# Filler products of the identity in TensorE's waits and loops of a token transformer

**Profile.** How to read it: one execution, slowest core, us unless ns; L and a number is a source line. 1 busy time by engine, 2 the same in 40 slices (tenths; PEclk the granted TensorE clock), 3 DMA queues, 4 the chain that set the end, 5 groups by cost and what they waited for, 6 DMA issues and landing times.

```text
span 1360.8 us, 33729 instructions; the slowest of 8 cores (1352.7 to 1360.8 us)
## 1 busy us (share of the span) xinstructions
PE 1016.5 (75%) x14105; PEld 665.7 (49%) x14105; DVE 924.0 (68%) x1693; ACT 683.1 (50%) x1118; POOL 572.5 (42%) x497
## 2 busy tenths in 40 slices
PE   5487878878887888778878866767667468494848
PEld 2155656756665667567656642322111125352724
DVE  4877677668767876786678768777767546727456
ACT  2456655656565656556556646556566342251311
POOL 2742356323545333563233238567787451141001
PEclk9568889988989998799889978877567755555558
DMA  5243222252213431222232343223231010000000
GB/s 155 61 127 85 63 82 64 64 139 74 72 41 86 116 106 42 77 63 73 56 82 65 85 108 104 74 65 80 74 81 31 19 42 0 1 1 0 1 0 8
DMA packets 81307, 87.29 MB, mean 64 GB/s; under 512 B 48562, under 2 KB 49890, under 8 KB 81156
## 3 DMA queue, kind: packets, MB, share of 16 engines
q1 hardware_dynamic: 81156, 85.14, 23.3%
HBM read 61.64 MB, written 10.89 MB: 53 GB/s over the span
## 4 chain that ended last, share of the span: by engine, by line
PE 43%; DVE 28%; ACT 11%; POOL 7%; issue 6%; DMA 4%; SPq 1%; ACTq 0%; DVEq 0%; POOLq 0%
PE bank L211 19%; PE bank L586 4%; DVE dev L902 4%; DVE spec L927 3%; DVE dev L894 3%; POOL rows L1150 3%; PE bank L1364 3%; POOL spec_y L1150 2%; DVE newton L873 2%; PE bank L474 2%; PE bank L531 2%; DVE newton L875 2%; DVE rows L947 2%; DMA scale<-rstd_dram 2%; ACT rows L793 2%
## 5 line engine op out<-in xcount | busy, mean ns | idle before, releaser
L1141 POOL TENSOR_TENSOR hidden<-dev,hidden 128x512 f16<-128x512 f32 x160 | 189.3, 1183 | 459.8 <-ACT hidden L746 459.8
L742 ACT ACTIVATE dev<-dev,shift,gain 128x512 f32<-128x512 f32 x160 | 130.4, 815 | 195.9 <-DVE dev L902 195.1
L731 ACT ACTIVATE squares<-dev 128x512 f32<-128x512 f32 x160 | 100.9, 631 | 154.3 <-DVE dev L894 153.1
L894 DVE TENSOR_SCALAR dev<-bank,bias 128x512 f32<-128x512 f32 x160 | 119.5, 747 | 86.3 <-PE bank L211 82.8
L902 DVE TENSOR_TENSOR dev<-dev,scale 128x512 f32<-128x512 f32 x160 | 142.6, 891 | 12.7 <-DMA scale<-rstd_dram 12.1
L211 PE MATMUL bank<-inv_y,half_inv 104*128 104x256 f16 x768 | 118.8, 294 | 12.9 <-DVE half_inv L884 12.9
L211 PE MATMUL bank<-hidden,conv_w 128*128 128x512 f16 x384 | 120.3, 427 | 0.8 <-DVE dev L894 0.8
L211 PEld LDWEIGHTS bank<-fwd_y,rows 128*128 128x128 f16 x1536 | 102.9, 167 | 6.0 <-issue 2.1
L211 PE MATMUL bank<-fwd_y,rows 128*128 128x52 f16 x1536 | 105.8, 222 | 0.0
L746 ACT ACTIVATE hidden<-dev 128x512 f16<-128x512 f32 x160 | 101.0, 631 | 5.1
L211 PEld LDWEIGHTS bank<-inv_y,half_inv 104*128 104x128 f16 x768 | 85.3, 149 | 33.7 <-DVE half_inv L884 20.3
(11 more groups left out here) (277 smaller groups left out, 2042.3 us busy)
## 6 DMA issues: line engine op xcount, KB each, us to landing
scale<-rstd_dram SPq DMA_DIRECT2D x160, 256.0 KB, 3.7
mix_w<-in_mix_w SPq DMA_DIRECT2D x16, 624.0 KB, 7.1
mix_w<-hidden SPq DMA_DIRECT2D x132, 64.0 KB, 2.0
rstd_dram<-rstd SPq DMA_DIRECT2D x160, 32.0 KB
spec_dram<-stage SPq DMA_DIRECT2D x32, 156.0 KB, 3.2
mixed_in<-spec_dram SPq DMA_DIRECT2D x16, 312.0 KB, 3.4
variants<-hidden SPq DMA_DIRECT2D x60, 64.0 KB, 2.1
hidden<-in_x SPq DMA_DIRECT2D x4, 192.0 KB, 2.6
```

The costliest lines, as they stand in the source:

```text
L731: act.activation(squares[:, (t % SQ) * CHUNK:(t % SQ + 1) * CHUNK], dev_chunk(g, t), ACT.Square).then_inc(s["square_ready"], 1)
L742: act.activation(chunk, chunk, ACT.Gelu if 1 <= P < LAYERS else ACT.Identity, bias=shift[:, P:P + 1], scale=gain[:, P:P + 1]).then_inc(s[" ...
L894: dve.tensor_scalar(dev_chunk(g, t), conv_bank(g, t)[:], 1 / W_SCALE, bias[:, P:P + 1], ALU.mult, ALU.add).then_inc(s["dev_ready"], 1)
L1141: pool.tensor_tensor(state[:, QCOLS + t * CHUNK:QCOLS + (t + 1) * CHUNK], dev_chunk(g, t), state[:, t * CHUNK:(t + 1) * CHUNK], ALU.subtra ...
```

**Timings so far.**

- time, median of 3 (lowest to highest): 1367.08 us (1367.01 to 1369.07)
- the profiled execution: 1362.61 us, span of its slowest core 1360.8 us
- PE / DVE / ACT / POOL busy: 75% / 68% / 50% / 42% of the span
- granted TensorE clock, by core: 0.788 to 0.82, core 6 (shown): 0.788
- PEclk in 40 slices: `9568889988989998799889978877567755555558`
- PE busy in 40 slices: `5487878878887888778878866767667468494848`

**Reference program.**

```python
h = _L0_tok_ref(x, ...)                                   # the tower
h = jnp.concatenate([cls_tok broadcast, h], axis=1)       # 65 tokens an image
h = h + _L0_attn_ref(_layernorm(h), ...)                  # a: windows of 64, 8 heads of 8
h = h + _L0_ffn_ref(_layernorm(h), ...)                   # b: 8 experts of 64 -> 128 -> 64, top 2
h = h + _L1_attn_ref(_layernorm(h), ...)                  # c: linear attention, 4 heads of 32
h = h + _L1_ffn_ref(_layernorm(h), ...)                   # d: 64 -> 256, 8 experts of 256 -> 64, top 1
```

**Modification.** Products of the identity matrix, read as bf16, by 512 columns of itself are added, each writing a whole bank whose content nothing reads afterwards. Two stand in each of the 8 turns of stage a's loop that mix, after the transposes of the probabilities; one in each of the 27 turns of stage b's loop; two in each of the 6 turns of stage c's loop; and 40 after each of the three waits for the last result of a stage, ahead of the wait for the next stage's tokens.

```diff
     OUT_LAG = 3
+    LOOP_FILL, UNIT_FILL, NORM_FILL = 2, 1, 40
...
         pe.wait_ge(s["qk_act"], NIMG // 8)
+        filler = ident.bitcast(BF16)
+        moving = filler.unsqueeze(1).to_broadcast([128, 2, 256])
+
+        def fill(n, spare):
+
+            for _ in range(n):
+                nc.tensor.matmul(spare[:], filler[:, 0:128], moving, start=True, stop=True)
...
                 mix(n - 1)
+                fill(LOOP_FILL, bank[2])
             if n < NP:
                 values(n)
...
         pe.wait_ge(s["proj_taken"], NG)
+        fill(NORM_FILL, bank[7])
...
             if u < len(units):
                 hid_b(u)
+            fill(UNIT_FILL, bank[7])
             if u >= OUT_LAG:
                 out_b(u - OUT_LAG)
         pe.wait_ge(s["y_taken"], NT)
+        fill(NORM_FILL, bank[7])
...
                 q_ps(n)
+            fill(LOOP_FILL, bank[7])
             if 1 <= n <= NK:
                 turn_keys(n - 1)
                 context(n - 1)
...
         pe.wait_ge(s["w_taken"], NG)
+        fill(NORM_FILL, bank[7])
```

**After the run.** The kernel now needs 1.4% more time.

The kernel with the fillers takes 1386.26 us (median of 4 runs, 1382.82 to 1392.22) against 1367.05 us before: a ratio of 1.0143, with an interval of 1.0104 to 1.0181. It is slower by 19 us.

A forecast was written before the change was run, and what follows sets the result against it. TensorE was taken as the busiest engine in the token stages, at the lower clock. Stage a +7, stage b -13, stage c -8 and stage d about -1 summed to -15 us: 1352 us, range 1328 to 1378.

The forecast's parts named there:

- the strongest way to the other side: Waits and loops: clock falls back in idle rests, loops too sparse; 25 us of fillers, less slack, 1387 us; slower 0.33.
- the rise in stage b: Stage b: dense first four units and fillers raise the clock; a unit goes from 1.99 to 1.23 us, -13 us.
- the hold in stage c: Stage c: starts soon behind its fillers; the clock holds over most of its 45 us, giving -8 us.
- stage a: Stage a's loop: fillers thin among narrow fp32 products, no clock rise expected, 16 x 0.46 = +7 us.
- the waits: Three waits: 40 fillers take 18 us at low clock, about 11 if it rises, against 15.4 or more; cost little.
- Stage d: Stage d, which gets no loop fillers: a gain of about -1 us.

**Why the prediction was wrong.**

The forecast was 1352 us, a gain of 15 from a higher TensorE clock in the token stages, with a range of 1328 to 1378. The measured time was 1386 us, 19 us slower than before. It lies where the strongest way to the other side put it: the loops stay too sparse to raise the clock, and the fillers are paid, for 1387 us. That this came within 1 us is partly luck: it had added 20 us for the loops, which grew by 17.3, and about 2 us of the rest come from ahead of the token stages.

**The main cause.** The 55 fillers in the loops stand in the path of TensorE, which is busy 18.73 of 20 us in stage b, and there the clock stayed at 0.50 (1.2 GHz). At 0.425 us each they take 23.4 us, and the three stages with loops of fillers grew by 17.3. With the loops' fillers alone, and none in the waits, the kernel took 1384.16 us, a ratio to before of 1.0148, the whole loss; with the waits' fillers alone it took 1367.36 us, a ratio of 1.0007, no loss.

**What failed: the rise in stage b.** The prediction reasoned that the first four units and their fillers were dense, so the clock would rise, a unit would go from 1.99 to 1.23 us, and the stage would gain 13 us. With one filler a unit these first units ran 5.5 us of 416- and 512-column products without a break, and the clock did not rise, on any core; TensorE on the slowest core (us, busy, granted clock, DMA):

```profile
1194.66:1200.16 5.50, 5.50 (x13) 0.50 0.01 3
```

The unit went to 2.36 us, +0.37, and the stage from 74.43 to 84.05 us, which is 27 turns times 0.36. The reasoning rested on one sight of a rise, in stage d, and took any run of wide products for its like. Stage d's own rows hold a warning: four pairs of 416-column products without a break at 1323 us before, for 3.7 us, did not raise it; six-packs of 512 columns on 128 rows did, 3.0 to 5.7 us after the first of them over the cores. One filler more made the difference: with two a unit, in stage b alone, the clock rose to 1.00 in the first units on all eight cores, 3.5 to 5.8 us after the first product. On six of them that is sooner than the 5.5 us that had passed with one filler and no rise. There a unit took 1.55 us.

**Also failed: the hold in stage c.** Stage c was to start soon behind its fillers, keep the upper clock and gain 8 us. On the slowest core the clock fell 0.3 us into its transposes, and the stage took 67.95 us in place of 65.27 on the median core. It was not only the idle rest of the wait that lost it: with 57 fillers, which reached up to the transposes, the clock fell 4.2 us into stage c and 2.2 us into stage b, over short breaks and thin products, and the kernel was still slower than before, by a ratio of 1.0121.

**Right in kind: stage a and the waits.** For stage a no rise and +7 us were forecast; it had no rise and +5 us (93.68 against 88.69): two fillers take 0.85 us at the lower level where 0.92 was counted, a turn grew by 0.72, and one wait of 0.7 us for ScalarE is gone. The waits' 40 fillers were forecast to take about 11 us and to cost little; ahead of stage b they took 11.0, against a wait of 17.2 us before, and cost nothing.

**Stage d**, forecast at -1, came to +0.24 us: its clock, too, was down again before its first wide product.

**Why even a raised clock brought nothing.** With two fillers a unit the products of stage b ran at 1.00 through the first chunk. Then VectorE's reductions held TensorE up at the chunk's end, it was busy 1.37 of 4 us, the clock fell, and the units of the next chunk cost 2.79 us with their two fillers until it rose again. Gain and loss nearly cancelled: 76.32 us against 74.43. With four a unit the clock was up in most of the stage, but the fillers took 0.87 us a unit even so, and the unit was back at 1.99 us. A filler is paid at either level; the raise has to save more than that. It also saves less than the prediction had it: without its fillers a unit took about 1.1 us at the upper level (1.55 less two, or 1.99 less four), not half of 1.99.

The Trainium skill, "TensorE: Matmul & The Clock Gate", section "Part 1: The HAM clock gate", says that the gate is set by how busy TensorE has been recently. This case shows that busy time as a profile counts it does not tell the level: stage b was busy 19.55 of 20 us at 0.50 in one window. The same page of the Trainium skill, section "Wait — 56ns, not 53.3ns?", gives 426.7 ns from start to start for 512 columns at the lower level and 215.7 at the upper; the trace agrees, with 0.85 us for two fillers and 0.87 us for four.

**What stays open.** By subtraction about 2 of the 19 us lie ahead of stage a, whose start on a core scattered between 1072 and 1100 us over all the profiled executions of kernels whose code is the same up to there; the slowest core sets the time, and no run here says what moves it. No run separates what kept the clock down under a busy TensorE: few columns, few rows, fp32, or the fillers' share of the time. And no run has the 57 fillers in the waits without those in the loops, so what the faster transposes alone are worth is not shown.

**What to carry to other kernels.**

Filler products in a wait that is longer than they are cost nothing here (a ratio of 1.0007), but what they raise is worth nothing either unless the work behind them holds it: look at the clock in windows of 1 us from the last filler into the next stage. Filler products in a loop that TensorE bounds are paid for the most part at once (17.3 of 23.4 us here), so put the unit's price at both levels beside the number of fillers that it needs, and count the stage's other waits, at which the clock falls again. One stretch where the clock rose says little of a loop with other products; try the raise in that loop alone first.

**What the runs showed of the hardware that was not expected.**

- With 57 fillers in the waits TensorE was busy for 19.00 us of the 19 from 1196 to 1215 us, partly with 16-bit products of 416 and 512 columns, and the clock fell at the beginning and did not rise again: the profile's busy share and the granted clock are two things.
- The same instructions met two outcomes in one execution: with the loops' fillers alone the clock rose in stage c on cores 1, 2 and 7 (62.3 us) and not on the five others (68.2 us); with the whole change it rose there on one core (64.6 us), and with 57 fillers in the waits on four (61.5 to 64.0 us). In stage b with two fillers a unit the cores spread from 74.5 to 79.9 us, where without fillers all eight lay within 0.05.
